# Four dependency names for one staging tile, and one call for two weight loads, in a state-space and feed-forward layer

**Profiler page.** How to read it: one execution, slowest core, us unless ns; L and a number is a source line. 1 busy time by engine, 2 the same in 40 slices (tenths; PEclk the granted TensorE clock), 3 DMA queues, 4 the chain that set the end, 5 groups by cost and what they waited for, 6 DMA issues and landing times.

```text
span 3907.9 us, 44409 instructions; the slowest of 8 cores (3882.0 to 3907.9 us)
## 1 busy us (share of the span) xinstructions
PE 2241.1 (57%) x14408; PEld 1410.7 (36%) x14408; DVE 1384.4 (35%) x3154; ACT 1414.5 (36%) x2167; POOL 92.4 (2%) x156
## 2 busy tenths in 40 slices
PE   0000026848484857676775748484848576766766
PEld 0000013525252534343443525252525344444444
DVE  1024036161524334252516160615343342516121
ACT  4530013343434343333434343434343333334333
POOL 0000100000000000000000000000000000000000
PEclk9999997979797978888887979797979888888878
DMA  6687442727273645546363727273645555463745
GB/s 202 207 183 156 107 135 86 256 86 257 92 256 132 217 171 183 205 173 215 134 234 116 260 89 260 90 262 108 239 149 199 189 178 210 153 229 116 252 143 186
DMA packets 177522, 695.04 MB, mean 178 GB/s; under 512 B 78568, under 2 KB 78734, under 8 KB 110480
## 3 DMA queue, kind: packets, MB, share of 16 engines
q1 hardware_dynamic: 151312, 591.53, 46.0%
q0 software_dynamic: 25984, 100.67, 7.0%
HBM read 608.27 MB, written 67.11 MB: 173 GB/s over the span
## 4 chain that ended last, share of the span: by engine, by line
PE 48%; DVE 19%; DMA 15%; issue 9%; ACT 7%; DVEq 1%; ACTq 0%; POOLq 0%; SPq 0%; POOL 0%
PE pb L888 21%; PE pcA L905 11%; PE pcB L905 11%; DMA sx<-x 3%; DMA w2s<-scr_w2t 2%; DVE junk L608 2%; DVE junk L809 2%; DVE junk L779 2%; DVE mo L924 2%; DVE junk L641 2%; PE pb L708 2%; DMA scr_w1b<-n1tm 2%; ACT tt L927 2%; PE pcA L754 1%; DMA scr_w2b<-n1tm 1%
## 5 line engine op out<-in xcount | busy, mean ns | idle before, releaser
L888 PE MATMUL pb<-n2fm,w1s 128*128 128x256 bf16 x8192 | 1073.8, 275 | 11.5 <-DVE u L714 10.0
L895 ACT ACTIVATE gel<-pb,b1col,a1col 128x256 bf16<-128x256 f32 x1024 | 574.7, 564 | 1189.5 <-PE pb L888 1189.1
L888 PEld LDWEIGHTS pb<-n2fm,w1s 128*128 128x128 bf16 x8192 | 807.3, 99 | 332.3 <-issue 30.6
L905 PE MATMUL pcA<-w2s,gel 128*128 128x512 bf16 x2048 | 618.7, 384 | 248.7 <-ACT gel L895 240.9
L905 PE MATMUL pcB<-w2s,gel 128*128 128x512 bf16 x2048 | 617.6, 384 | 0.0
L924 DVE TENSOR_TENSOR mo<-pcA,b2rep 128x1024 f32<-128x1024 f32 x32 | 39.2, 1225 | 1500.1 <-PE pcA L905 1464.7
L905 PEld LDWEIGHTS pcA<-w2s,gel 128*128 128x128 bf16 x2048 | 195.9, 98 | 298.2 <-issue 275.2
L754 PE MATMUL pcA<-cC,ys 128*128 128x512 bf16 x256 | 89.1, 508 | 356.9 <-DVE mo L770 323.7
L905 PEld LDWEIGHTS pcB<-w2s,gel 128*128 128x128 bf16 x2048 | 202.4, 99 | 249.0 <-issue 12.6
L669 PE MATMUL pt<-id,n1tm 128*128 128x128 bf16 x512 | 47.6, 267 | 362.0 <-DVE n1fm L673 335.3
L639 ACT ACTIVATE junk<-sx 128x1024 bf16<-128x1024 f32 x64 | 67.6, 1057 | 408.2 <-DMA sx<-x 403.1
(11 more groups left out here) (272 smaller groups left out, 2281.6 us busy)
## 6 DMA issues: line engine op xcount, KB each, us to landing
w1s<-scr_w1t SPq DMA_DIRECT2D x256, 1024.0 KB, 5.4
w2s<-scr_w2t SPq DMA_DIRECT2D x256, 1024.0 KB, 6.5
sx<-x POOLq DMA_DIRECT2D x32, 1024.0 KB, 7.8
out<-outb POOLq DMA_DIRECT2D x64, 512.0 KB, 2.9
outb<-w SPq DMA_DIRECT2D x32, 512.0 KB, 4.2
tt<-w SPq DMA_DIRECT2D x32, 512.0 KB, 5.0
scr_w1b<-n1tm POOLq DMA_DIRECT2D x8, 1024.0 KB, 7.6
scr_w2b<-n1tm POOLq DMA_DIRECT2D x8, 1024.0 KB, 5.2
```

Source lines behind the costliest of these rows:

```text
L888: pe(lambda e, k=k, bk=bk, wr=wr, hbq=hbq, hf=hf: e.matmul(pb[bk][:, 0:256], w1s[wr][:, k * 512 + hbq * 128: k * 512 + hbq * 128 + 128], n ...
L895: act(lambda e, hb=hb, bk=bk, gs=gs: e.activation(gel[gs][:, :], pb[bk][:, 0:256], AF.Gelu, bias=b1col[:, hb:hb + 1], scale=a1col[:, hb:hb ...
L905: pe(lambda e, hb=hb, mg=mg, ng=ng, wr=wr, gs=gs, hbq=hbq: e.matmul(pcm[mg][:, ng * 512:(ng + 1) * 512], gel[gs][:, mg * 128:(mg + 1) * 12 ...
```

**Old kernel.**

| | before |
|---|---|
| median of 2 runs | 3909.6 us (3904.76 to 3914.43) |
| profiled execution, its own time | 3909.47 us |
| its span | 3907.9 us (cores 3882.0 to 3907.9 us) |
| TensorE busy | 2241.1 us (57%) |
| VectorE busy | 1384.4 us (35%) |
| ScalarE busy | 1414.5 us (36%) |
| DMA, mean over the span | 178 GB/s |
| chain that ended last, by what it ran through | PE 48%, DVE 19%, DMA 15%, issue 9%, ACT 7% |
| w1s loads, w2s loads | 256 and 256 of 1024 KB |

**Computes.**

```python
# x: (16, 4096, 1024) f32, H = 1024 channels, P = 256 states, 4096 hidden
def block(x):
    x = x + layernorm(ssm(layernorm(x)))
    x = x + layernorm(ffn(layernorm(x)))
    return x

def ssm(x):      # Bu = x @ B; 2x2 linear recurrence over time; y = C ys; + x * D
    Bu = einsum('blh,pht->blpt', x, B_mat)
    ys = associative_scan(M, F(Bu))
    Cy = einsum('blpt,hpt->blht', ys, C_mat)
    return Cy[..., 0] - Cy[..., 1] + x * D_vec

def binarize(w): return mean(abs(w), axis=1, keepdims=True) * sign(w)
def ffn(x):
    h = gelu(x @ binarize(w1).T + b1)          # w1: (4096, 1024)
    return h @ binarize(w2).T + b2             # w2: (1024, 4096)
```

**Change tried.** The name "n1tm" becomes four names, one for each quarter, wherever the tile is written or read. The two functions that load a w1 piece and a w2 piece become one that loads both; it is called where the w2 load was called. Before the first round the order of the four loads goes from w1, w1, w2, w2 to w1, w2, w1, w2.

```diff
                 act(lambda e, buf=buf, blk=blk:
                     e.activation(n1tm[:, blk * 1024:(blk + 1) * 1024], buf, AF.Sign),
-                    reads=[bres], writes=["n1tm"])
+                    reads=[bres], writes=[f"n1tm.{blk}"])
             dma("gp", lambda e, chunk=chunk: e.dma_start(
...
-                reads=["n1tm"], writes=["s_w1b"], sem="dws")
+                reads=["n1tm.0", "n1tm.1", "n1tm.2", "n1tm.3"], writes=["s_w1b"], sem="dws")
...
             dve(lambda e: e.tensor_scalar(n1tm[:, :], n1tm[:, :], st3[:, 4:5], None, ALU.mult, ALU.bypass),
-                reads=["n1tm", "st3.q"], writes=["n1tm"])
+                reads=["n1tm.0", "n1tm.1", "n1tm.2", "n1tm.3", "st3.q"], writes=["n1tm.0", "n1tm.1", "n1tm.2", "n1tm.3"])
...
-        trb2 = [("n1fm", n1fm[:, 0:1024]), ("n2fm", n2fm[:, 0:1024]), ("n1tm", n1tm[:, 0:1024])]
+        trb2 = [(["n1fm"], n1fm[:, 0:1024]), (["n2fm"], n2fm[:, 0:1024]), (["n1tm.0"], n1tm[:, 0:1024])]
...
             for i in range(4):
                 act(lambda e, i=i, xt=xtiles[i]: e.activation(n1tm[:, i * H:(i + 1) * H], xt, AF.Identity,
                                                 scale=st1[:, 12 + i:13 + i], bias=st1[:, 8 + i:9 + i]),
-                    reads=[xres[i], "st1.rs", "st1.nm"], writes=["n1tm"])
+                    reads=[xres[i], "st1.rs", "st1.nm"], writes=[f"n1tm.{i}"])
...
                     pe(lambda e, i=i, k=k, bk=bk: e.transpose(
                         pt[bk][:, k * 128:(k + 1) * 128], n1tm[:, i * H + k * 128: i * H + (k + 1) * 128], id16[:, :]),
-                        reads=["n1tm", "id16"], writes=[PT[bk]])
+                        reads=[f"n1tm.{i}", "id16"], writes=[PT[bk]])
...
                 dve(lambda e, m=m: e.tensor_tensor(dtm[:, m * H:(m + 1) * H], drep[:, :], n1tm[:, m * H:(m + 1) * H], ALU.mult),
-                    reads=["drep", "n1tm"], writes=["dtm"])
+                    reads=["drep", f"n1tm.{m}"], writes=["dtm"])
...
-        def emit_w1_load(g):
+        def emit_piece_load(g):
             if NPIECE_TOTAL is not None and g >= NPIECE_TOTAL[0]:
                 return
-            piece, wr = g % 8, g % 2
+            piece = g % 8
+            wr = g % 2
             dma("sp", lambda e, piece=piece, wr=wr: e.dma_start(
                 out=w1s[wr][:, :], in_=s_w1t[piece, :, :]),
                 reads=["s_w1t"], writes=[f"w1s{wr}"], sem=f"dw1{wr}")
-
-        def emit_w2_load(g):
-            if NPIECE_TOTAL is not None and g >= NPIECE_TOTAL[0]:
-                return
-            piece, wr = g % 8, g % 2
             dma("sp", lambda e, piece=piece, wr=wr: e.dma_start(
                 out=w2s[wr][:, :], in_=s_w2t[piece, :, :]),
                 reads=["s_w2t"], writes=[f"w2s{wr}"], sem=f"dw2{wr}")
...
                 for hb in range(1, 32):
                     ffn1(hb)
                     ffn2(hb - 1)
-                    if hb % 4 == 3:
-                        emit_w1_load(gbase + hb // 4 + 2)
                     if (hb - 1) % 4 == 3:
-                        emit_w2_load(gbase + (hb - 1) // 4 + 2)
+                        emit_piece_load(gbase + (hb - 1) // 4 + 2)
                 ffn2(31)
-                emit_w2_load(gbase + 9)
+                emit_piece_load(gbase + 9)
...
         NPIECE_TOTAL = [NU * 16]
-        emit_w1_load(0)
-        emit_w1_load(1)
-        emit_w2_load(0)
-        emit_w2_load(1)
+        emit_piece_load(0)
+        emit_piece_load(1)
```

More of the change, by code:

```diff
@@ L375, in build_program @@
                     e.activation(n1tm[:, q4 * 1024:(q4 + 1) * 1024], buf, AF.Sign),
-                    reads=[bres], writes=["n1tm"])
+                    reads=[bres], writes=[f"n1tm.{q4}"])
             dve(lambda e: e.tensor_tensor(st3[:, 4:5], st3[:, 4:5], st3[:, 5:6], ALU.add), reads=["st3.q"], writes=["st3.q"])
@@ L381, in build_program @@
             dve(lambda e: e.tensor_scalar(n1tm[:, :], n1tm[:, :], st3[:, 4:5], None, ALU.mult, ALU.bypass),
-                reads=["n1tm", "st3.q"], writes=["n1tm"])
+                reads=["n1tm.0", "n1tm.1", "n1tm.2", "n1tm.3", "st3.q"], writes=["n1tm.0", "n1tm.1", "n1tm.2", "n1tm.3"])
             dma("gp", lambda e, chunk=chunk: e.dma_start(
                 out=s_w2b[chunk * 128:(chunk + 1) * 128, :], in_=n1tm[:, :]),
-                reads=["n1tm"], writes=["s_w2b"], sem="dws")
+                reads=["n1tm.0", "n1tm.1", "n1tm.2", "n1tm.3"], writes=["s_w2b"], sem="dws")
         trb1 = [("n1fm", n1fm), ("n2fm", n2fm)]
@@ L400, in build_program @@
                 out=bap, in_=s_w2b[:, hb * 128:(hb + 1) * 128], transpose=True),
-                reads=["s_w2b"], writes=[nm], sem=f"dtr{hb % 3}")
+                reads=["s_w2b"], writes=nm, sem=f"dtr{hb % 3}")
             dma("gp", lambda e, hb=hb, bap=bap: e.dma_start(
                 out=s_w2t[hb // 4, :, (hb % 4) * 1024:(hb % 4 + 1) * 1024], in_=bap),
-                reads=[nm], writes=["s_w2t"], sem=f"dwb{hb % 3}")
+                reads=nm, writes=["s_w2t"], sem=f"dwb{hb % 3}")
         def emit_table(Cd, Bd, cresC, cresB, sres, sres2, colw, basen, ncols):
```

**Effect.** Change in run time: -0.23%.

The changed kernel takes 0.9977 of the time of the kernel before (95% interval 0.9968 to 0.9987). On 3909.6 us that is 9.0 us less (5.1 to 12.5). Its median over 43 runs is 3911.22 us, that of the kernel before over 42 runs 3923.19 us; these medians also hold executions in which some cores ran at a lower clock and took several per cent longer, which the ratio leaves out. Neither median is the base that the forecast had (3909.6 us, from 2 runs), so the ratio is the better measure.

A forecast was written before the change was run, and what follows sets the result against it. The prediction took TensorE to set the pace in 16 rounds, with scratch DRAM stores and the first round's x load and layer norm where the diff acts. 3909.6 - 3 - 2 gave about 3904.5 us; it predicted 3904, range 3888 to 3918.

The forecast's parts named there:

- The preparation stage: Preparation before the rounds: the store still reads all four quarters of n1tm, so nothing starts earlier, 0 us.
- The weight loads of the main loop: Main loop: w1 loads, written one block later, wait for the same matmul in the same queue order, 0 us.
- The rival: Main loop: 256 w1 loads each leave one block later, a third showing, 148 us more; 0.03 for over 2% slower.
- The first round's transposes: First round, before the projection: transposes follow each n1tm activation instead of the fourth, gaining 3 us.
- Later rounds: Rounds after the first: transposes wait 22.58 us for copies into n1fm, not for n1tm, so 0 us.
- The order of the first four weight loads: Before the first round: second w1 load leaves later, so x may land sooner, gaining 2 us, 0 to 5.

**Why the prediction was right in kind and too small in size.**

The changed kernel is 9.0 us faster (5.1 to 12.5) than the kernel before, and the gain comes once, ahead of the first projection: 5.5 us because one 1 MB weight load no longer competes with the first load of x, and 3.9 us because the first transposes no longer wait for all four quarters of n1tm. Together 9.3 us before rounding. The forecast had both and no other, but for 5 us and not 9.

**The preparation stage, forecast 0 us: held.** Store, multiply and next chunk still cover all four quarters. The x load, which follows that stage, was first issued at 512.1 us on the mean of eight cores before and 514.9 after, with cores of one execution up to 31 us apart; a difference of 2.8 us is nothing there (the four kernels run besides lie between 510.0 and 515.5).

**The weight loads of the main loop, forecast 0 us: held.** The rival was that each w1 load leaves one block later in hardware, since it stands later in the program: up to 4058 us. It leaves no later: the queue issues in order, w1 and w2 alternate in both kernels, and each load waits for the same matmul. The merged function alone leaves the program's instructions, their order and their waits identical. From first projection to end the two kernels take 3343.7 and 3342.3 us.

**The first round's transposes, forecast 3 us: held, slightly small.** From the activation that writes the first normalised quarter (n1tm) to the first projection matmul a core took 10.8 us before and 6.9 after; with the four names alone it was 6.95, with only the new order of loads 10.8. The 0.9 us missing from the forecast is the time of the four activations, which it left at 5.5 us. They took 4.64: one name for the tile also made each wait for the one before it, though they write different quarters.

**Later rounds, forecast 0 us: held.** TensorE's wait for the copies into n1fm is 22.58 us before and 22.57 after. There n1tm is ready long before: in the kernel before its fourth quarter was written by 819.4 us, and the wait ended at 843.9.

**The order of the first four weight loads, forecast 2 us, 0 to 5: mis-sized, and the step that failed.** The forecast was that one of four transfers leaves later, behind the last scratch store, and that x lands some 2 us sooner for it. From the issue of the x load to n1tm, the two kernels with both w1 loads ahead of that wait took 33.4 and 31.2 us, mean 32.3; the two with one ahead 26.6 and 27.1, mean 26.8. That is 5.5 us, nearly three times the forecast and at or just above the top of its bounds, as two executions with the same loads differ by 2.1 us. The forecast took no number from the trace for what that transfer competes with. The trace of before had it: in the 12 us from its issue the queue with x had moved 0.79 MB, some 0.25 MB of scratch store among it, of the 2 MB of x that the first layer norm needs, while the queue with the weights and C moved 2.45 MB. The x load then sat in the chain for 29.63 us, on the slowest core. With one w1 load held back x's queue moved 1.45 MB in that time and both x loads were in after 20.4 us, where it had been 27.2; with all weights held until x had landed it moved 2.50 MB, x was in after 12.8 us and n1tm began after 23.5. That weights and x compete although different engines issue them is also what the Trainium skill says (DMA: Bandwidth & Descriptors, section Issuing engines are not separate DMA queues): DMAs issued from SyncE and GpSimd run on the same 16 DMA engines and interleave. These bytes agree.

Nothing is given back: the first weight is used more than 100 us after the x load starts (641.69 against 519.5 us on the slowest core of the changed kernel). With all four weight loads held until x had landed, the time from the first projection to the end was 3341.0 us, no longer than before. That the measured median lies in the forecast's range says little: the predicted time of 3904 us was taken from a base of 3909.6 us that only two runs stood behind; the range of 3888 to 3918 is wide enough to hold no change at all; and the ratio, not the median of 3911.22 us, says what the change did.

What bounds this gain shows where all weights were held back: x was in after 12.8 us, 14 us sooner than before, but n1tm began only 10 us sooner. VectorE was still at work on C, began its sums over x after 14.7 us without waiting for x on any core, and n1tm followed 8.8 us later. From there on a faster x load gains nothing; no kernel was run in which C comes sooner.

What stays open: the two stretches were read from one profiled execution of each kernel, and the same start order gave 33.4 and 31.2 us in two of them, so the split of 9 us is good to about 2 us.

**What to carry to other kernels.**

Where the first useful work waits for a load, look at what other loads are in flight with it and when each is needed; a prefetch that has 100 us to spare should stand behind a wait that holds it back, not beside the load that the chain runs through. Look also at what ends just before that load: here the work on C took over after about 10 us of gain. One dependency name on a tile that is written in quarters costs twice, at the consumer and between the writers, but only where the consumer is waiting for it. And a one-time gain of a few microseconds in four milliseconds is better read from marks on all cores than from whole times.

**What the runs showed of the hardware.**

Two DMA queues with work at the same time didn't share evenly. In the 12 us from the issue of the x load, the queue with x and the last scratch store moved 0.79 MB against 2.45 MB on the other (means of eight cores, kernel before), and still 1.45 against 2.12 MB with one weight load less. Part of this may be that the weight and C loads were issued up to 1 us earlier; no run separates that. With the first weight loads held until x had landed, the queue with x moved 2.50 MB in the same 12 us.

Eight cores running the same preparation reached the first x load up to 31 us apart (499 to 530 us in the changed kernel, 499 to 519 before), and the one that came last was not the same core in the two.
